# Issuing the loads of sorted edge attributes from GpSimd instead of the sync engine

### What is the reference?

```python
hs = xs @ w_in2f_s / math.sqrt(B)
hv = jnp.einsum('nbc,bf->nfc', xv, w_in2f_v) / math.sqrt(B)
s, v = hs[idx_j], hv[idx_j]
h = ssp(f_ij @ W1 + b1)
Wij = (h @ W2 + b2) * rcut_ij[:, None]
...
edge = jnp.concatenate([...], axis=-1)   # products of s, v, Yr_ij and Wij
agg = jax.ops.segment_sum(edge.reshape(edge.shape[0], -1), idx_i, num_segments=n)
```

### Which lines change?

GpSimd issues the loads of sorted attributes on its own queue. The first two come behind the waits that the sync engine had; each later one stands in GpSimd's stream of gathers, at the second step of a radial, where the signal `at_free` was given, behind the wait for landed gathers and the waits for `t_pe` and `y_ok`. The sync engine now only waits for the last load before it goes on to the weights.

```diff
+        def sorted_quad(queue, qn, rpar):
+            queue.dma_start(at[:, rpar, :, :, :].rearrange("p s c w -> p (s c w)"),
+                            slots[bass.ds(qn * QUAD * QUAD * P, QUAD * QUAD * P), :].rearrange(
+                                "(p t) w -> p (t w)", p=P)).then_inc(ld_at[rpar], 16)
...
-            sp.wait_ge(adj_ok, BLOCKS)
-            for slot in range(ATTS):
-                sp.wait_ge(st_att[slot], ATT_DONE[slot])
-            def sorted_quad(qn, par):
-                if not isinstance(qn, int) or qn >= 2:
-                    sp.wait_ge(at_free, qn - 1)
-                    sp.wait_ge(t_pe, qn - 1)
-                    sp.wait_ge(y_ok, qn - 1)
-                sp.dma_start(...)
-            for qn in range(2):
-                sorted_quad(qn, qn)
...
-            steps(sp, RADIALS // 2, 1, 0, sorted_pair, skip=1)
-            sorted_quad(RADIALS - 1, 0)
+            sp.wait_ge(ld_at[(RADIALS - 1) % 2], loaded(RADIALS - 1, (RADIALS - 1) % 2))
...
-                    if s8 % QUAD == 1 and not (isinstance(st, int) and st < QUAD):
-                        last = (s8 - 2) % RING
+                    if s8 % QUAD == 1 and not (isinstance(st, int) and (st < QUAD or st + QUAD > STEPS)):
+                        last, rpar = (s8 - 2) % RING, (s8 // QUAD + 1) % 2
+                        qn = (st - s8) // 8 * 2 + s8 // QUAD + 1 if isinstance(st, int) else lap * 2 + s8 // QUAD + 1
+                        read = in_reg(pool, qn - 1)
                         pool.wait_ge(u_in[last], in_reg(pool, lap_u(st - 2, last, QUAD - skip)))
-                        pool.sem_inc(at_free, 1)
+                        pool.wait_ge(t_pe, read)
+                        pool.wait_ge(y_ok, read)
+                        sorted_quad(nc.gpsimd, qn, rpar)
...
+                pool.wait_ge(adj_ok, BLOCKS)
+                for slot in range(ATTS):
+                    pool.wait_ge(st_att[slot], ATT_DONE[slot])
+                for qn in range(2):
+                    sorted_quad(nc.gpsimd, qn, qn)
```

More of the change, by code:

```diff
@@ L326, in graph_layers @@
         dve_o, act_o = semaphores("dve_o act_o")
-        at_free, near_pe, near_ev, node_pe, node_ok = semaphores("at_free near_pe near_ev node_pe node_ok")
+        near_pe, near_ev, node_pe, node_ok = semaphores("near_pe near_ev node_pe node_ok")
         ld_w1, ld_mu, ld_w3, ld_next, split_ok = semaphores("ld_w1 ld_mu ld_w3 ld_next split_ok")
@@ L479, in _ @@
                 attributes(g, g % ATTS, g // ATTS)
-            sp.wait_ge(adj_ok, BLOCKS)
-            for slot in range(ATTS):
-                sp.wait_ge(st_att[slot], ATT_DONE[slot])
-            def sorted_quad(qn, par):
-                if not isinstance(qn, int) or qn >= 2:
-                    sp.wait_ge(at_free, qn - 1)
-                    sp.wait_ge(t_pe, qn - 1)
-                    sp.wait_ge(y_ok, qn - 1)
-                sp.dma_start(at[:, par, :, :, :].rearrange("p s c w -> p (s c w)"),
-                             slots[bass.ds(qn * QUAD * QUAD * P, QUAD * QUAD * P), :].rearrange(
-                                 "(p t) w -> p (t w)", p=P)).then_inc(ld_at[par], 16)
-            for qn in range(2):
-                sorted_quad(qn, qn)
-            def sorted_pair(i):
-                for par in range(2):
-                    sorted_quad(2 * i + par, par)
-            steps(sp, RADIALS // 2, 1, 0, sorted_pair, skip=1)
-            sorted_quad(RADIALS - 1, 0)
+            sp.wait_ge(ld_at[(RADIALS - 1) % 2], loaded(RADIALS - 1, (RADIALS - 1) % 2))
             sp.wait_ge(u_ev, BLOCKS)
@@ L911, in rest_of_program, with gather_dst @@
                 scatter_lap(laps, 1, REAL_CHUNKS - laps * 2 * OCT)
-                def gather_dst(st, par, s8):
+                def gather_dst(st, par, s8, lap=0):
                     if not valid(st):
@@ L938, in rest_of_program @@
                     for s8 in range(8):
-                        gather_dst(i * 8 + s8, s8 % 2, s8)
+                        gather_dst(i * 8 + s8, s8 % 2, s8, i)
                 for st in range(STEPS // 8 * 8, STEPS):
```

### Where does the old version spend its time?

How to read it: one execution, slowest core, us unless ns; L and a number is a source line. 1 busy time by engine, 2 the same in 40 slices (tenths; PEclk the granted TensorE clock), 3 DMA queues, 4 the chain that set the end, 5 groups by cost and what they waited for, 6 DMA issues and landing times. The chain is left out here.

```text
span 1480.3 us, 24751 instructions
## 1 busy us (share of the span) xinstructions
PE 1376.1 (93%) x6924; PEld 934.4 (63%) x6925; DVE 868.0 (59%) x2485; ACT 496.8 (34%) x1279; POOL 887.5 (60%) x927
## 2 busy tenths in 40 slices
PE   4888899999999999999999949999999979999998
PEld 2788788888884433344694836666666655686565
DVE  8777755555555668765424317988888855411111
ACT  7000000000006887773421315555555546311100
POOL 5777777777777777777777765777777730000000
PEclk9999999999999999999999969999999989999999
DMA  4778789878875552223201111222222240000000
GB/s 161 200 230 231 239 285 309 259 239 262 262 250 157 154 152 73 75 76 107 57 24 26 40 53 50 63 64 73 67 73 66 70 98 1 29 1 28 8 29 35
DMA packets 104169, 172.99 MB, mean 117 GB/s; under 512 B 20155, under 2 KB 54128, under 8 KB 104080
## 3 DMA queue, kind: packets, MB, share of 16 engines
q0 software_dynamic: 42832, 103.15, 23.7%
q10 hardware_dynamic: 27790, 39.30, 8.6%
q1 hardware_dynamic: 33458, 29.39, 6.4%
HBM read 153.74 MB, written 18.02 MB: 116 GB/s over the span
## 5 line engine op out<-in xcount | busy, mean ns | idle before, releaser
L900 POOL DMA_INDIRECT slots<-att,idx_s x313 | 315.2, 1007 | 105.6 <-issue 95.6
L874 POOL DMA_INDIRECT gath<-h_rows,idx x313 | 301.2, 962 | 96.3 <-issue 68.5
L1008 PEld LDWEIGHTS ps<-spread,gath 128*128 128x128 f32 x2504 | 308.6, 198 | 72.8 <-issue 44.3
L1008 PE MATMUL ps<-spread,gath 128*128 128x96 f32 x2504 | 314.9, 282 | 23.5 <-DMA gath<-h_rows,idx 14.5
L1030 PE MATMUL ps<-base_t,z 128*128 128x512 f32 (+1 forms) x640 | 321.8, 614 | 0.0
L930 POOL DMA_INDIRECT u<-u_rows,at x219 | 215.3, 983 | 66.7 <-issue 63.4
L1550 DVE TENSOR_TENSOR z<-z,ps 128x384 f32 x313 | 172.7, 552 | 102.0 <-PE ps L1008 89.8
L1221 PE MATMUL ps<-msg,hot 128*128 128x256 f32 x648 | 161.4, 392 | 20.2 <-DVE msg L1919 19.2
L1221 PEld LDWEIGHTS ps<-msg,hot 128*128 128x128 f32 x648 | 118.7, 191 | 81.1 <-DVE msg L1919 60.8
L610 ACT ACTIVATE z<-ps 128x512 f32<-128x512 f32 x5 | 3.0, 597 | 410.3 <-PE ps L1030 410.2
L1727 DVE TENSOR_TENSOR cnt<-cnt,ps 128x120 f32 x313 | 88.4, 282 | 64.1 <-PE ps L1328 51.2
(11 more groups left out here) (296 smaller groups left out, 1826.5 us busy)
## 6 DMA issues: line engine op xcount, KB each, us to landing
base_t<-in_bases_dram ACTq DMA_DIRECT2D x116, 256.0 KB
slots<-att SPq DMA_DIRECT2D x21, 256.0 KB, 5.3
at<-slots SPq DMA_DIRECT2D x21, 256.0 KB, 2.7
att<-in_attr_dram SPq DMA_DIRECT2D x79, 64.0 KB
gath<-h_rows,idx POOLq DMA_INDIRECT x313, 4.1
slots<-att,idx_s POOLq DMA_INDIRECT x313
u<-u_rows,at POOLq DMA_INDIRECT x219, 2.5
z<-in_x_dram SPq DMA_DIRECT2D x9, 256.0 KB, 5.4
```

Source lines behind the costliest of these rows:

```text
L874: nc.gpsimd.indirect_dma_start(out=gath[:, c % RING, :], out_offset=None, in_=h_rows, in_offset=bass.IndirectOffsetOnAxis(ap=idx[:, par, c ...
L900: nc.gpsimd.indirect_dma_start(out=slots, out_offset=bass.IndirectOffsetOnAxis(ap=idx_s[0:r, turn_of, c:c + 1], axis=0), in_=att_of[slot][ ...
L1008: last = mm(bank[:, k * SPREAD:(k + 1) * SPREAD], gath[:, h_slot, k * P:(k + 1) * P], s_of.rearrange("p b d -> p (b d)"), start=True, stop ...
```

### How fast was the old version?

| what | before |
|---|---|
| time, median of 3 runs (range) | 1480.34 us (1477.46 to 1480.58) |
| time of the profiled execution | 1482.19 us |
| its span | 1480.3 us |
| TensorE matmul busy | 1376.1 us (93%) |
| VectorE busy | 868.0 us (59%) |
| GpSimd busy | 887.5 us (60%) |
| chain that ended last: the gathers of `u` on GpSimd | 10% |
| loads `at<-slots` from the sync engine | 21, of 256 KB, 2.7 us to landing |

### What did the forecast say?

The prediction took GpSimd's stream of gathers to bound the message stage; 19 loads of about 1.25 us add 24 us to 1480 us, the added waits nothing, and it gave 1503 us, range 1492 to 1513.

### Faster or slower?

The kernel now needs 1.2% more time.

The kernel became slower: 1498.26 us (median of 6 runs, 1495.65 to 1498.79) against 1480.24 us before (1477.46 to 1481.43); ratio 1.0120, 95% interval 1.0107 to 1.0133. The profiled execution took 1500.39 us, with a span of 1498.7 us.

What follows compares the result with a forecast made beforehand.

Steps and rivals of the forecast that it cites:

- GpSimd sets the pace, and VectorE follows: Message stage: GpSimd's 231 gathers take 290 us and set the pace; VectorE waits 51 times, 32.0 us, for gathered rows.
- One load costs GpSimd 1.25 us, 19 of them 24 us: GpSimd's gather stream: each added load priced like its indirect transfers, with the 0.30 us gap, about 1.25 us; 19 cost 24 us.
- 24 us on 1480 us: Whole kernel: VectorE cannot hide the loads' 24 us and ends later by as much; forecast 1503 us.
- The size hardly matters: GpSimd's loads: indirect transfers of 128 rows take 0.96 us with 2 KB rows, 0.98 us with shorter ones.
- The added waits cost nothing: GpSimd's waits ahead of the loads: their events are already implied by its wait for the message ring, so given nothing.
- Gathers behind a load may land later, which doesn't hold GpSimd: GpSimd's queue: a load ahead of gathers may delay their landing once per radial; GpSimd doesn't wait for that.
- The rival named in the prediction: GpSimd's loads: nearly free within the 0.30 us gap, 1480 us; at 0.33 us each, 1487 us; chance of within 0.2%: 0.05.

### Why was the prediction right, and where its sum was off?

The prediction said: slower, 1503 us, between 1492 and 1513. Measured: 1498.26 us. Main cause of the outcome: in this stage GpSimd sets the pace with its stream of gathers, and the change puts 19 more issues into that stream, each 0.59 us long, 11.2 us in all; behind them gathers come to lie where VectorE holds them up, 5.7 us more. With a second load right behind each one, which shifts the gathers once more and takes the second part away, the kernel took 1504.19 us, 22.4 us more than before (19 to 30 us by its interval), and 38 times 0.59 us are 22.5 us.

- *GpSimd sets the pace, and VectorE follows.* Right. The last gather starts 17.6 us later and the span ends 18.4 us later; VectorE's waits for gathered rows go from 32.0 to 51.1 us.
- *One load costs GpSimd 1.25 us, 19 of them 24 us.* This is the step that was mis-sized. It took GpSimd's indirect transfers, 0.96 us and a gap of 0.30 us, as the nearest rows. A plain load takes 0.59 us, starts without a gap behind the gather and leaves the next gather's gap as it was: 11.2 us, less than half. A gather through a list of indices is not a measure for a plain transfer.
- *24 us on 1480 us.* The sum is 1504 us, 1 us above the forecast. No run shows a gain from the signal that GpSimd no longer gives: in the kernel before, the idle time ahead of the gather behind that signal is 0.31 us in the mean, as it is ahead of the others.
- *The size hardly matters.* Right: with an extra load of 16 KB in place of 256 KB, GpSimd is busy for the same 0.6 us.
- *The added waits cost nothing.* Right: with the loads back on the sync engine and the waits kept on GpSimd, the ratio to the kernel before is 1.0004 (0.9988 to 1.0020).
- *Gathers behind a load may land later, which doesn't hold GpSimd.* The landing did not show as a cost: with an extra load of 16 KB on GpSimd the kernel took 1494.96 us, and with one of 256 KB 1493.55 us.
- *Not in the sum: longer gathers.* The load shifts the gathers against VectorE's work. In the kernel after, one gather in four steps mostly starts just behind the start of VectorE's comparison `hot` (0.60 us from its start to the next operation's) and waits until that is nearly over: 1.25 us in the mean in place of 0.95, 5.6 us over 19 of them. That the prediction came within 5 us is in part luck: this term, which it didn't have, filled part of what the load was priced too high.

What holds a gather is read from the rows. In eight profiles, 312 gathers of less than 1.6 us start well inside a VectorE operation with two operands in SBUF, and each ends 0.85 to 0.95 us after VectorE's next operation starts: it waits for the one operation that it met and then takes its usual time. A few others, four before and four after, wait through more of VectorE's row and take 1.9 to 3.0 us. The Trainium skill, "SBUF — State Buffer", section "Who interferes with whom", states that a `tensor_tensor` with both inputs in SBUF "contends with GpSimd's reads", and that the order of issue decides which of the two blocks. The trace agrees for the gathers, which were held when they came second; plain loads were not: 29 that started inside such operations took 0.58 to 0.61 us like all others.

The rival named in the prediction was a load that GpSimd hands over within its gap, or at the sync engine's 0.33 us. For the issue alone, the price of 0.33 us was nearer than the forecast's: the measured 0.59 us lies 0.26 us above it and 0.66 us below 1.25 us. The rival didn't come out since the load takes none of its time from the gap, and 0.59 us, 19 times, lie on the stream that ends last.

The same skill, "DMA: Bandwidth & Descriptors", section "SWDGE vs HWDGE vs iDMA", gives plain transfers to the queues of the sync and scalar engines and irregular ones to GpSimd; the ratio of 1.012 for plain loads moved to GpSimd agrees for this kernel.

### What carries over to other kernels?

Before a transfer goes to another queue, look whether the engine that issues it has time there: here an idle sync engine issued these loads at no cost that shows, and on GpSimd, which had no idle time in the stream but its 0.30 us between gathers, each cost its full issue of 0.59 us. Price it by the same kind of transfer (plain or indirect) on the same engine; here 16 KB and 256 KB took the same time to issue. Where GpSimd's gathers run beside VectorE, a shift of half a microsecond can also change which gathers are held up, so a sum of issue times alone may be some microseconds off, here 5.7 of 17.6 us.

### What did the runs show of the hardware that was not expected?

- A plain load of 256 KB and one of 16 KB both keep GpSimd busy for about 0.59 us; a gather of 128 rows 0.94 us or more. Behind a gather the load starts without the 0.30 us that lie ahead of each gather.
- A gather that starts inside a VectorE operation on two SBUF operands waits until that operation is nearly over and then takes its usual 0.95 us (1.33 us for the one shown of the kernel after); a plain load that starts there does not wait (0.58 to 0.61 us, 29 cases).
- In each profile two to six gathers wait on through the operations that follow, in 31 of 33 cases up to the first with a PSUM operand, and take 1.76 to 3.00 us. Why these and not the others is open.
